# Attention of a three-layer transformer: single score and maximum banks regrouped 4 and 3, one maximum per head, high parts of q and k cast on GpSimd

### What does this kernel compute?

```python
def _attention(y, qkv_w, qkv_b, out_w, out_b):
    b, t, d = y.shape
    hd = d // H
    qkv = y @ qkv_w + qkv_b
    q, k, v = jnp.split(qkv, 3, axis=-1)
    ...
    scores = jnp.einsum('bhqd,bhkd->bhqk', q, k) / math.sqrt(hd)
    attn = jax.nn.softmax(scores, axis=-1)
    out = jnp.einsum('bhqk,bhkd->bhqd', attn, v)
    out = out.transpose(0, 2, 1, 3).reshape(b, t, d)
    return out @ out_w + out_b
```

### Which lines change?

The seven banks that the two rings used are dealt anew: four single banks for scores and three single banks for the other ring. Each `mx` pair now takes two entries of that ring, each with a semaphore count of its own, and VectorE takes one maximum of 128x512 for each head in place of one instruction over two heads. For the tiles of q and k that are made inside the attention loop (batches 1 to 3 of a layer), ScalarE writes only the f32 copy; GpSimd casts the high part from it and then subtracts. The waits for the stack transfers of the batch before go with the cast to GpSimd.

```diff
--- before.py
+++ after.py
@@ -684,7 +684,7 @@
 K_DMAS, Q_DMAS = [6, 6, 6, 9], [6, 0, 6, 6]
 NSTK = len(K_DMAS)
 NLOW = NK + NQK
-NST = 3
+NST, NMX = 4, 3
 WEIGHTS_AT = {10: ((0, False), (1, False)), 11: ((0, True),), 12: ((2, False), (1, True)), 14: ((2, True),)}
 LAST_TILES = ("tok", 0), ("tok", 1), ("tok", 2), ("chan", 0), ("tok", 3), ("proj", 0), ("chan", 1), ("proj", 1), ("chan", 2), \
     ("proj", 2), ("chan", 3), ("proj", 3)
@@ -699,8 +699,8 @@
 
 def lead_of(prepared):
 
-    firsts = [("mx", p, t) for p in range(2) for t in range(NT)] + [("maxT",)]
-    values, rest = [("v", t) for t in range(NT)], [("mx", p, t) for p in range(2, LEAD) for t in range(NT)]
+    firsts = [("mx", p, t, par) for p in range(2) for t in range(NT) for par in range(2)] + [("maxT",)]
+    values, rest = [("v", t) for t in range(NT)], [("mx", p, t, par) for p in range(2, LEAD) for t in range(NT) for par in range(2)]
     return firsts + values + rest if prepared else values + firsts + rest
 
 
@@ -708,7 +708,7 @@
 
     for what in lead_of(prepared):
         if what[0] == "mx":
-            yield "mx", 0, what[1], what[2]
+            yield ("mx", 0, *what[1:])
         elif what[0] == "v":
             yield "v", 0, what[1]
         else:
@@ -718,7 +718,8 @@
             bm, pm = pair_of_unit(b, U)
             for i in range(2):
                 if bm < B:
-                    yield "mx", bm, pm, 2 * (U % 2) + i
+                    for par in range(2):
+                        yield "mx", bm, pm, 2 * (U % 2) + i, par
                 if i == 0 and b + 1 < B and U in (8, 10, 12, 14):
                     yield "v", b + 1, (U - 8) // 2
                 if i == 0 and b > 0 and U in (7, 9, 11, 13):
@@ -849,7 +850,7 @@
         oP = sb("o_parts", [128, 2, XB], F16)
         y = sb("branch", [128, 2, C])
         st_slots = [ps(f"st{i}") for i in range(NST)]
-        mx_slots = [ps(f"mx{i}", (128, 1024)) for i in range(2)]
+        mx_slots = [ps(f"mx{i}") for i in range(NMX)]
         av = ps("av")
 
         MM, ST = places(max_ring(prepared)), places(score_ring(prepared))
@@ -963,7 +964,14 @@
                 if r < NK:
                     pool.wait_ge(s_str, ST["h", b, r] + 1)
                 else:
+                    if r == NK:
+                        for i in range(NSTK):
+                            pool.wait_ge(s_stk[i], stacked(i, b - 1))
+                            if b == 1 and Q_DMAS[i]:
+                                pool.wait_ge(s_q0[i], 16 * Q_DMAS[i])
                     pool.wait_ge(s_str, ST["qk", b, r - NK] + 1)
+                    M = HD_ROWS[r - NK]
+                    done(pool.tensor_copy(PT[0:M, 0, r - NK, :], v32[0:M, (NLOW * b + r) % 3, :]))
                 if r == 2:
                     pool.wait_ge(s_lo[b], 2)
                 low_part(pool, T, h_of(b), b, r).then_inc(s_lo[b], 1)
@@ -1071,14 +1079,9 @@
 
             def qk(b, c):
                 M, n = HD_ROWS[c], ST["qk", b, c]
-                if b > 0 and c == 0:
-                    for i in range(NSTK):
-                        act.wait_ge(s_stk[i], stacked(i, b - 1))
-                        if b == 1 and Q_DMAS[i]:
-                            act.wait_ge(s_q0[i], 16 * Q_DMAS[i])
                 taken(b, NK + c)
                 act.wait_ge(s_st, n + 1)
-                for to in (PT[0:M, 0, c, :], v32[0:M, (NLOW * b + NK + c) % 3, :]):
+                for to in (PT[0:M, 0, c, :],) * (b == 0) + (v32[0:M, (NLOW * b + NK + c) % 3, :],):
                     a = act.activation(to, st_slots[n % NST][0:M, :], ACT.Identity, bias=qkb[0:M, c:c + 1], scale=QK_SCALE / WS)
                 a.then_inc(s_str, 1)
 
@@ -1144,9 +1147,9 @@
 
             def max_slot(key):
                 n = MM[key]
-                if n >= 2:
-                    pe.wait_ge(s_mmr, n - 1)
-                return mx_slots[n % 2]
+                if n >= NMX:
+                    pe.wait_ge(s_mmr, n - NMX + 1)
+                return mx_slots[n % NMX]
 
             def score_slot(key):
                 n = ST[key]
@@ -1205,15 +1208,14 @@
                     pe.wait_ge(s_stk[i], stacked(i, b))
                     if b == 0 and Q_DMAS[i]:
                         pe.wait_ge(s_q0[i], 16 * Q_DMAS[i])
-                to = max_slot(("mx", b, p, t))
+                to = [max_slot(("mx", b, p, t, par)) for par in range(2)]
                 for par in range(2):
                     at0 = 64 * par
-                    mm = pe.matmul(to[:, par * 512:(par + 1) * 512], QS[at0:at0 + KS_ROWS, b % 2, p, t * 128:(t + 1) * 128],
-                                   KS[at0:at0 + KS_ROWS, b % 2, p, :], start=True, stop=True)
-                mm.then_inc(s_mm, 1)
+                    pe.matmul(to[par][:], QS[at0:at0 + KS_ROWS, b % 2, p, t * 128:(t + 1) * 128],
+                              KS[at0:at0 + KS_ROWS, b % 2, p, :], start=True, stop=True).then_inc(s_mm, 1)
 
             def transpose_maxima(b, g):
-                pe.wait_ge(s_mmr, gathered(("mx", b, 2 * g + 1, NT - 1)))
+                pe.wait_ge(s_mmr, gathered(("mx", b, 2 * g + 1, NT - 1, 1)))
                 pe.transpose(max_slot(("maxT", b, g))[0:16, 0:128], MX[:, (4 * b + g) % 2, :], ident[:]).then_inc(s_mm, 1)
 
             def scores(b, U, p):
@@ -1249,7 +1251,8 @@
                 pe.wait_ge(s_small, 16 * 6)
             for what in lead_of(prepared):
                 if what[0] == "mx":
-                    scores_for_max(0, *what[1:])
+                    if what[3] == 0:
+                        scores_for_max(0, *what[1:3])
                 elif what[0] == "v":
                     v_tile(0, what[1])
                     if what[1] == NT - 1:
@@ -1315,19 +1318,18 @@
                 dve.tensor_scalar_add(ve[:], mv[:, :, 1:2].squeeze(2), EPS).then_inc(s_var, 1)
 
             def take_max(b, p, t):
-                key = ("mx", b, p, t)
-                dve.wait_ge(s_mm, MM[key] + 1)
-                at0 = 4 * (p % 2) + t
-                dve.tensor_reduce(MX[:, (4 * b + p // 2) % 2, :].rearrange("p (i j) -> p i j", i=2)[:, :, at0:at0 + 1].squeeze(2),
-                                  mx_slots[MM[key] % 2][:].rearrange("p (i k) -> p i k", i=2), AX_X, ALU.max,
-                                  negate=True).then_inc(s_mmr, 1)
+                for par in range(2):
+                    n, at0 = MM["mx", b, p, t, par], 8 * par + 4 * (p % 2) + t
+                    dve.wait_ge(s_mm, n + 1)
+                    dve.tensor_reduce(MX[:, (4 * b + p // 2) % 2, at0:at0 + 1], mx_slots[n % NMX][:], AX_X, ALU.max,
+                                      negate=True).then_inc(s_mmr, 1)
 
             def maxima_row(b, g):
                 k, n = 4 * b + g, MM["maxT", b, g]
                 if k >= 2:
                     dve.wait_ge(s_md[k % 2], 32 * (k // 2))
                 dve.wait_ge(s_mm, n + 1)
-                dve.tensor_scalar(MT[:, k % 2, :], mx_slots[n % 2][0:16, 0:128], 1.0 / ROW_ONE, None, ALU.mult).then_inc(s_mmr, 1)
+                dve.tensor_scalar(MT[:, k % 2, :], mx_slots[n % NMX][0:16, 0:128], 1.0 / ROW_ONE, None, ALU.mult).then_inc(s_mmr, 1)
 
             def v_rows(b, t):
                 n = MM["v", b, t]
@@ -1336,13 +1338,13 @@
                     if b >= 2:
                         dve.wait_ge(s_av, 16 * (b - 1))
                 dve.wait_ge(s_mm, n + 1)
-                dve.scalar_tensor_tensor(V[:, b % 2, t, :, 0:D], mx_slots[n % 2][:, 0:C].rearrange("p (h d) -> p h d", d=D), 1.0 / WS,
+                dve.scalar_tensor_tensor(V[:, b % 2, t, :, 0:D], mx_slots[n % NMX][:, 0:C].rearrange("p (h d) -> p h d", d=D), 1.0 / WS,
                                          bv[:].rearrange("p (h d) -> p h d", d=D), ALU.mult, ALU.add).then_inc(s_mmr, 1)
 
             def o_rows(b, t):
 
                 n = MM["tok", b, t]
-                o = mx_slots[n % 2][:, 0:512].rearrange("p (h e) -> p h e", e=32)
+                o = mx_slots[n % NMX][:, 0:512].rearrange("p (h e) -> p h e", e=32)
                 if b == B - 1 and t >= 2:
                     dve.wait_ge(s_av, 16 * B - 1)
                     dve.wait_ge(s_mmr, gathered(("tok", b, t - 1)))
@@ -1362,7 +1364,7 @@
                 elif NT * b + t >= 2:
                     dve.wait_ge(s_x, NT * b + t - 1)
                 dve.wait_ge(s_mm, n + 1)
-                dve.scalar_tensor_tensor(y[:, t % 2, :], mx_slots[n % 2][:, 0:C], 1.0 / WS, bp[:], ALU.mult, ALU.add).then_inc(s_mmr, 1)
+                dve.scalar_tensor_tensor(y[:, t % 2, :], mx_slots[n % NMX][:, 0:C], 1.0 / WS, bp[:], ALU.mult, ALU.add).then_inc(s_mmr, 1)
 
             def low(r):
                 if r < NK:
@@ -1419,7 +1421,8 @@
                 dve.wait_ge(s_small, 16 * 6)
             for what in lead_of(prepared):
                 if what[0] == "mx":
-                    take_max(0, *what[1:])
+                    if what[3] == 0:
+                        take_max(0, *what[1:3])
                 elif what[0] == "v":
                     v_rows(0, what[1])
                 else:
```

### What does the profiler show before the change?

How to read it: one execution, slowest core, us unless ns; L and a number is a source line. 1 busy time by engine, 2 the same in 40 slices (tenths; PEclk the granted TensorE clock), 3 DMA queues, 4 the chain that set the end, 5 groups by cost and what they waited for, 6 DMA issues and landing times. The chain is left out here.

```text
span 1910.2 us, 28438 instructions
## 1 busy us (share of the span) xinstructions
PE 1658.2 (87%) x10090; PEld 801.8 (42%) x10090; DVE 1184.6 (62%) x2541; ACT 1036.8 (54%) x1950; POOL 461.5 (24%) x770
## 2 busy tenths in 40 slices
PE   7799967788887996888877999999999688887898
PEld 2335624223223663323323566666666322332465
DVE  4566644677675674667775664554444677677565
ACT  1311103577775663676775555555546377767553
POOL 2111131334434014324434000000002333444100
PEclk9999998799999998899999999999999799999999
DMA  5130002211101103001102101020100211010000
GB/s 145 41 77 1 1 1 62 55 29 38 32 8 36 46 1 88 23 24 31 38 1 84 36 1 62 1 62 1 35 1 14 75 38 28 16 35 1 29 26 25
DMA packets 43390, 64.49 MB, mean 34 GB/s; under 512 B 12921, under 2 KB 30977, under 8 KB 43251
## 3 DMA queue, kind: packets, MB, share of 16 engines
q1 hardware_dynamic: 38450, 59.82, 11.6%
q0 software_dynamic: 4800, 2.87, 0.6%
HBM read 38.76 MB, written 2.39 MB: 22 GB/s over the span
## 5 line engine op out<-in xcount | busy, mean ns | idle before, releaser
L1321 DVE TENSOR_REDUCE a_minus_max<-a_mx 128x2 f32<-128x1024 f32 x384 | 466.9, 1224 | 183.8 <-PE a_mx L1211 179.1
L1092 ACT ACTIVATE a_exp_scores<-a_st 128x512 f32<-128x512 f32 x768 | 417.2, 598 | 150.9 <-PE a_st L1228 138.9
L1911 DVE TENSOR_TENSOR m_hidden_parts<-m_hidden,m_hidden_parts 128x512 f16<-128x512 f32 x216 | 148.7, 690 | 294.5 <-ACT m_hidden L1724 294.3
L1724 ACT ACTIVATE m_hidden_parts<-m_hidden,mlp_b 128x512 f16<-128x512 f32 x216 | 148.2, 686 | 196.7 <-PE m_hidden L81 196.6
L1785 PE MATMUL m_out<-m_w_even,m_hidden_parts 128*128 128x288 f16 x1728 | 232.1, 286 | 0.0
L81 PE MATMUL m_hidden<-h_mlp_parts,w_parts 128*128 128x512 f16 x864 | 216.3, 387 | 8.2 <-PEq L821 8.2
L1228 PE MATMUL a_st<-q_stack,k_stack 55*128 55x512 f16 x768 | 152.4, 389 | 74.3 <-ACT a_exp_scores L1092 72.4
L1240 PE MATMUL a_av<-a_exp_scores,a_v_with_ones 128*32 128x512 f32 x1536 | 206.6, 612 | 2.5 <-ACT a_o_T L1099 2.5
L1211 PE MATMUL a_mx<-k_stack,q_stack 54*128 54x512 f16 x768 | 156.5, 402 | 50.7 <-DVE a_minus_max L1321 32.3
L1785 PEld LDWEIGHTS m_out<-m_w_even,m_hidden_parts 128*128 128x128 f16 x1728 | 169.0, 98 | 64.8 <-issue 0.6
L1228 PEld LDWEIGHTS a_st<-q_stack,k_stack 55*128 55x128 f16 x768 | 41.8, 93 | 292.8 <-ACT a_exp_scores L1092 195.3
(11 more groups left out here) (300 smaller groups left out, 2447.3 us busy)
## 6 DMA issues: line engine op xcount, KB each, us to landing
k_stack<-qk_parts SPq DMA_DIRECT2D x252, 36.0 KB
raw_weights<-in_w SPq DMA_DIRECT2D x6, 1152.0 KB, 5.7
q_stack<-qk_parts SPq DMA_DIRECT2D x108, 54.0 KB
ada_weights<-in_ada_w SPq DMA_DIRECT2D x2, 1944.0 KB, 15.2
raw_weights<-in_w SPq DMA_DIRECT2D x3, 1296.0 KB, 6.4
m_w_raw<-in_w SPq DMA_DIRECT2D x3, 1296.0 KB, 6.5
raw_weights<-in_qkv_w SPq DMA_DIRECT2D x3, 864.0 KB, 5.1
raw_weights<-in_w SPq DMA_DIRECT2D x18, 144.0 KB, 6.1
```

The source lines that it names most:

```text
L1092: act.activation(E[:, U % 2, hd, :], st_slots[n % NST][:], ACT.Exp, scale=float(D) ** -0.5 / ROW_ONE).then_inc(s_str, 1)
L1321: dve.tensor_reduce(MX[:, (4 * b + p // 2) % 2, :].rearrange("p (i j) -> p i j", i=2)[:, :, at0:at0 + 1].squeeze(2), mx_slots[MM[key] % 2] ...
L1724: a = act.activation(to, hb[f % 3][:], ACT.Gelu_apprx_tanh, bias=b1[:, n, f:f + 1], scale=1.0 / WS)
L1911: dve.tensor_tensor(Hs[:, 1, f % 3, :], g32[:, F % 2, :], Hs[:, 0, f % 3, :], ALU.subtract).then_inc(s_hs, 1)
```

### How long did it take before?

| | |
|---|---|
| time, median of 3 runs | 1907.71 us (1907.57 to 1908.97) |
| the profiled execution: its time / its span | 1911.91 us / 1910.2 us |
| mean granted TensorE clock | 0.968 of full |
| busy: TensorE, VectorE, ScalarE, GpSimd | 87%, 62%, 54%, 24% |

### Did it help?

About level: a run takes 0.43% less time than it did.

The changed kernel takes 1903.64 us against 1912.39 us for the kernel before, medians of 13 runs each side by side. The ratio is 0.9957 with a 95% interval of 0.9942 to 0.9972: about 8 us faster, where some 45 were forecast, and just above the forecast's range of 1825 to 1900 us. (The kernels were all timed beside the kernel before on the chip that they ran on, which gave that kernel 1912 to 1914 us. So ratios are compared, not times.)

What follows compares the result with a forecast made beforehand. The prediction took TensorE, the fullest engine in attention, to be held by its in-order queue's waits. Its terms, -65 + 5 + 15, gave about -45 us, so 1862 us, between 1825 and 1900; faster 0.78, same 0.07, slower 0.15.

Steps and rivals of the forecast that it cites:

- the second instruction: VectorE, attention: one 512-column maximum per head, about 685 ns each; 768 of them 526 us busy against 466.9.
- the moved bank: PSUM rings in attention: a fourth score bank frees about 65 us; three single banks for maxima cost 15 us of waits.
- the cast: q/k tiles: a 687 ns cast leaves ScalarE for 45 of 50 tiles, 31 us; GpSimd's added cast fits its unit.
- The fourth score bank frees TensorE of its waits for exponentials: TensorE before score matmuls: a pair waits only for the pair before the previous one; about 65 of 72 us go.
- Three single banks for maxima cost 15 us of TensorE's waits: TensorE before maximum matmuls: a pair starts only after the first maximum of the pair before; 15 us added.
- a rival: Shorter, shared maximum ring: TensorE waits nearly every pair, 59 us land, half of 72 returns, about 1930 us; slower had 0.15.
- VectorE's idle time: VectorE before its maxima: 183.8 us idle, so much of the added 59 us of work fills gaps.
- VectorE's own cost: VectorE's split maxima: 59 us more busy time, of which about 5 us falls in the lead-in of the three layers.
- The cast on GpSimd fits and is off the path: GpSimd: added cast, bounded by its 1159 ns subtraction, fits a unit over 3 us; needed only by the next batch.
- ScalarE's relief of 31 us: ScalarE: freed of a 687 ns cast for 45 of 50 q/k tiles, 31 us, supporting the 65 us gain.

### Why was the prediction right in direction and wrong in size?

The change makes the kernel only 8 us faster because two parts of it that are large work against each other: single banks in place of double ones gain 36 us, and the bank that then goes from the maxima to the scores costs 18. Taken one after the other, each step timed beside the kernel before (its ratio), and the step in us of 1912:

| step | ratio | step |
|---|---|---|
| two maxima of 512 columns in place of one of 1024, double banks kept | 1.0054 | +10 us |
| the same maxima in four single banks in place of two double banks | 0.9867 | -36 us |
| one of the four banks moved to the scores, so four and three | 0.9959 | +18 us |
| the cast of q's and k's high parts moved to GpSimd: the whole change | 0.9957 | 0 us |

The intervals are about 0.0017 to either side, so a step is known to some 5 us. The best measured deal was three banks for scores and four for maxima with the cast on GpSimd, 0.9828 of the kernel before: the fourth score bank, taken from the maxima, is the part of the change that costs most.

The direction came out right by luck. In this order the steps that the prediction counted (the second instruction, the moved bank, the cast) add up to a loss of 28 us, and the step that makes the kernel faster is not among its terms.

The traces show where the steps fall. A unit is taken from the first weight load of its scores to that of the next unit; 189 units of one execution are counted, without the last of each layer, and the rest of the execution is 1175 to 1180 us in all five. A filler tile is here a value, token or projection tile or a transpose of maxima, which all take a place in the ring of maxima between the pairs.

| kernel | 105 units with a filler tile | 84 units without |
|---|---|---|
| before | 415 us | 320 us |
| two maxima, double banks | 423 us | 321 us |
| two maxima, four single banks, three for scores | 391 us | 322 us |
| one of the four moved to the scores | 417 us | 307 us |
| the whole change | 419 us | 303 us |

**The fourth score bank frees TensorE of its waits for exponentials: right for the wait, not for the time.** About 65 of 72.4 us were to go; 59 went (72.4 to 13.1). The time came back only in the units without a filler tile (322 to 307 us), among them those in which h, q and k tiles go through the score ring.

**Three single banks for maxima cost 15 us of TensorE's waits: the step that failed.** The wait rose by 49 us (32.3 to 81.0), 21 of them in units with a filler tile, 14 in units of scores and maxima alone, 10 in the lead-ins, 4 elsewhere. With the same maxima in four banks and three for scores it was 26.0. So the moved bank, priced at a gain of 50 us (65 less 15), cost 18 us where nothing else was changed. The prediction argued that a pair of maxima now waits only for the first maximum of the pair before, and that the second, 685 ns, covers the next pair's 402 ns matmul. That shows that VectorE stays fed; but it is TensorE whose queue stands, from its arrival at the pair until that maximum is done (0.64 us in the unit without other tiles), with the `av` matmuls behind it. And behind a filler tile, which holds the third bank, the pair waits for the second maximum too (0.45 us in the unit shown further down). The ring that was one and a half pairs deep was the scores' before and is the maxima's after. The prediction named a rival, that TensorE would wait for VectorE at nearly every pair and the kernel take 1930 us: that was nearer in mechanism, but took the wait for exponentials to fall only by half and lacked the gain of the single banks as well.

**VectorE's idle time was no room.** With each maximum cut to half its columns the changed kernel fell by 3.1%, the kernel before by 2.2%: VectorE held TensorE before the change too, and holds it more after. The prediction took VectorE's 183.8 us of idle time as room. That idle time was spent waiting for TensorE (179.1 us of it), which waited for VectorE elsewhere in its order. VectorE is also the slower reader, with 2.54 us for four maxima against 2.24 us of ScalarE for four exponentials in a row (kernel before). Whether the short ring is dearer for that reason was not tried by itself, and the units without any further tile do not show it: 3.07 us with four banks for maxima, 3.09 with three, the cast on ScalarE in both.

**VectorE's own cost: over-estimated in busy time.** The instruction was sized right (685 ns forecast, 685 measured), but 768 of them are 492 us busy, not 526, since each overlaps the next; against 467 before that is 25 us, not 59. Split in the double banks, it cost 10 us of time, where the sum had 5. The Trainium skill, in "Perfetto Trace Analysis", section "Optimizing Scalar/DVE Operations", says that part of an instruction's profiled latency overlaps with the next instruction; the trace agrees, with four maxima in 2.54 us where four times 685 ns would be 2.74.

**A gain that the prediction did not have: single banks, 36 us.** The ring of maxima also takes the filler tiles. In a double bank each value, token or projection tile, 288 or 512 columns wide, held half of the ring; in a single bank it holds a quarter, and needs only one bank to come free. The gain is all in the units with such a tile (423 to 391 us); in the units without, four single banks gained nothing (321 to 322 us), since a pair waits for both of its banks ahead of its first matmul, and a run of pairs alone finds four single banks no deeper than two double ones. A unit with a value tile and a transpose of maxima shows it. The kernel before (timeline of the weight loads, which show when TensorE could go on):

```profile
825.57 0.10 PEld L1228 LDWEIGHTS a_st<-q_stack,k_stack 55*128 55x128 f16 x2 [0.84 <-ACT a_exp_scores L1092]
...
827.08 0.10 PEld L1228 LDWEIGHTS a_st<-q_stack,k_stack 55*128 55x128 f16 x2 [0.24 <-issue]
827.51 0.10 PEld L1211 LDWEIGHTS a_mx<-k_stack,q_stack 54*128 54x128 f16 x2 [0.33 <-DVE a_minus_max L1321]
827.93 0.09 PEld L1217 LDWEIGHTS a_mx<-identity,a_minus_max 128*16 128x16 f32 x1 [0.33 <-DVE a_v_with_ones L1339]
...
829.16 0.10 PEld L1228 LDWEIGHTS a_st<-q_stack,k_stack 55*128 55x128 f16 x2 [0.84 <-ACT a_exp_scores L1092]
```

the same unit with single banks, four for maxima and three for scores, the cast on ScalarE:

```profile
818.60 0.10 PEld L1228 LDWEIGHTS a_st<-q_stack,k_stack 55*128 55x128 f16 x2 [0.84 <-ACT a_exp_scores L1093]
...
820.10 0.10 PEld L1228 LDWEIGHTS a_st<-q_stack,k_stack 55*128 55x128 f16 x2 [0.24 <-issue]
820.12 0.10 PEld L1212 LDWEIGHTS a_mx<-k_stack,q_stack 54*128 54x128 f16 x2
820.64 0.09 PEld L1217 LDWEIGHTS a_mx<-identity,a_minus_max 128*16 128x16 f32 x1 [0.43 <-DVE a_minus_max L1322]
...
821.87 0.10 PEld L1228 LDWEIGHTS a_st<-q_stack,k_stack 55*128 55x128 f16 x2 [0.84 <-ACT a_exp_scores L1093]
```

and after the whole change, with three single banks for maxima:

```profile
826.62 0.10 PEld L1230 LDWEIGHTS a_st<-q_stack,k_stack 55*128 55x128 f16 x2 [0.84 <-ACT a_exp_scores L1095]
...
828.12 0.10 PEld L1230 LDWEIGHTS a_st<-q_stack,k_stack 55*128 55x128 f16 x2 [0.24 <-issue]
828.67 0.12 PEld L1214 LDWEIGHTS a_mx<-k_stack,q_stack 54*128 54x128 f16 x2 [0.45 <-DVE a_minus_max L1324]
...
830.26 0.10 PEld L1230 LDWEIGHTS a_st<-q_stack,k_stack 55*128 55x128 f16 x2 [0.84 <-ACT a_exp_scores L1095]
```

The pair of maxima behind the value tile loads 0.43 us after the scores in the first (827.51 against 827.08), 0.02 us after in the second and 0.55 us after in the third, and the unit is 3.59, 3.27 and 3.64 us long. In all, weight loads of maxima matmuls stood 64.1 us for VectorE before, 36.2 with four single banks, and 132.1 after the whole change (a line from each kernel's list of waits: total, number, longest):

```profile
PEld a_mx L1211 <- DVE a_minus_max L1321: 64.1, 90, 3.3
PEld a_mx L1212 <- DVE a_minus_max L1322: 36.2, 31, 3.4
PEld a_mx L1214 <- DVE a_minus_max L1324: 132.1, 159, 2.8
```

The Trainium skill says, in the same section of "Perfetto Trace Analysis", that where ScalarE or VectorE are not saturated but cause bubbles on other engines, breaking up instructions may allow work to be completed sooner. The runs agree with a condition: broken up with one release of the double bank it cost 0.5%; with a bank and a release for each piece it gained 1.3%. How much of the 36 us is the earlier release and how much the smaller hold of the filler tiles was not tried apart.

**The cast on GpSimd fits and is off the path: right.** It took 611 ns, about half of the 1159 ns that were allowed for it, and putting it back on ScalarE left the time as it was (0.9959 against 0.9957). But ScalarE's relief of 31 us was counted as help, and with four score banks it helped nothing.

### What carries over to other kernels?

When one in-order engine feeds two rings, a bank taken from one for the other moves the wait; price it at the engine that must stand still, from its arrival to the release, and do not take it for covered because the reader stays fed. Look at the tiles that come in between: ask how much of a ring each holds and what the next pair must wait for behind it. Here the gain lay in tiles that held more of a ring than they filled, and not in the number of score banks; and the same seven single banks dealt three and four in place of four and three were 1.3% apart, so try both. Idle time of a reader is no room if it is spent waiting for the engine that waits for it.

### What was not expected of the hardware?

Maxima out of PSUM overlap: one of 512 columns shows 685 ns, four in a row take 2.54 us, 635 ns each. Idle time ahead of an instruction is not what its wait costs: with half of the columns left out of the maxima, the kernel before lost 25 us of the matmuls' idle time for maxima (32.3 to 7.6) and 43 us of its time. The weight loads' wait for the same maxima fell by 46 (64.1 to 18.6) while their wait for exponentials rose by 12 (195.3 to 207.4). And when one of four single banks went from the maxima to the scores, the matmuls' two waits fell by 7 us in sum (for maxima 23.9 to 78.4, for exponentials 73.5 to 11.7) and the kernel became 18 us slower.
